# Another order of loads and fills in the first stage of a gated attention and expert kernel on eight cores

## The chip, the cores and the metric

One Trainium2 chip, all 8 cores. Each core computes 4 of the 32 batch entries, with its own copy of the weights, and no core waits for another. The metric is the device time of one execution in microseconds, which is that of the slowest core. Each core has TensorE (PE in the profile; PEld is its weight load), VectorE (DVE), ScalarE (ACT), GpSimd (POOL) and SyncE (SP), each with an instruction queue of its own. Semaphores order the work between them, and DMAs are issued from a queue and run beside it.

## The reference

All values are float32. B is 32, C 64, T 256; there are 8 heads of 8 channels, and 8 experts of 176 hidden units, of which each row uses two.

```python
def attention(x, c):                      # (B, C, T); projections over C
    q, k, v = heads(Wq x + bq), heads(Wk c + bk), heads(Wv c + bv)
    q, k = rotary(q), rotary(k)           # t * cos + swapped(t) * sin, per position and channel of a head
    return Wo (softmax(q k^T / sqrt(8)) v) + bo

def experts(x):                           # rows of length T
    w = softmax over the two largest of x Wg^T, zero elsewhere
    return sum_e w[e] * ((silu(x W1[e]^T) * (x W2[e]^T)) W3[e]^T)

x = x + tanh(g_xattn) * attention(layernorm(x), ctx)
x = x + tanh(g_ffn) * experts(layernorm(x))
```

## The kernel before

The whole kernel is one program of instructions written out by hand for each engine; the order of the calls in the blocks for sync, tensor, scalar, vector and gpsimd is the order of each queue. A core holds its four batch entries as two pairs (`p` is 0 or 1) of 128 rows by 256 positions, in the tiles xt (x) and ct (context). Attention runs over eight groups (`n` from 0 to 7, four per pair) of four heads each.

**Loads.** SP issues every load (lines 234 to 250). The first ten are ct of pair 0, the first two matrices of wp (the projection weights), xt of pair 0, the other three matrices of wp, tab, xt and ct of pair 1, cst, gts and wo. Then come the expert weights, through a ring of four buffers, w_raw. tab holds the cosines and sines of the rotation for all 128 rows and five columns of biases. cst holds the selection matrices, the identity and a row of indices. Sizes: xt and ct 128 KB each per pair, wp 128 and 192 KB, tab 258.5 KB, cst 324 KB.

**First stage.** VectorE fills zeros_b and two of three buffers of kM with zeros, takes the statistics of x (710, 714), and GpSimd works out the inverse root (957, 959), ahead of which stand its own fills of kM and sel_r (995, 996), and behind which stand the fills of vE (999, 1003). VectorE then writes xn (718) and rotates k and q of pair 0 (`rotate`, 721 to 751). For pair 1 ScalarE copies the projections (574, 575) and GpSimd rotates them (961 to 974). TensorE multiplies zeros six times (`warm`, 261), projects k of pair 0, waits for xn, and projects q, k of pair 1 and v (266, 279). ScalarE writes ones into kM (641), copies the selection matrices from cst into the four diagonal blocks of sel_r, which was filled with zeros (567), and then copies and masks.

**A group.** `stack_k` (299) and `stack_q` (308) bring the four heads of a group into the form for the scores, by two matmuls each with sel_r, over all 128 rows. The results are copied out by ScalarE (589, 595) and VectorE (763, `mask_k`). `score` (320) multiplies, VectorE takes row maxima (771, `row_max`), `add_max` (330) adds them, `score_t` (342) forms the transposed scores, ScalarE takes exponentials (608), and `weigh` (357) multiplies them with vE, on 32 columns of the array at a time, side by side. TensorE's queue has the groups interleaved (lines 443 to 533), with `project_q(1, ...)` in the first one. The end is the expert stage, for one pair after the other.

The waits that matter around the change: `stack_k` needs k_rest, sel_ready and, for n = 1, the masks; line 445 needs the load of wo; `copy_sel` needs cst and sel_zeroed; `rotate` on VectorE and GpSimd needs tab; and `inverse_root` needs the statistics.

Of the kernel before, what the change touches and what calls it, by code (L numbers as in the profile page):

```python
# [30 lines left out]
P = 128  # L31
# [23 lines left out]
A_COS, A_SIN, A_BIAS = 0, T, 2 * T  # L55
A_ALL = A_BIAS + 5
# [19 lines left out]
def rope_tables():  # L76
    inv = np.float32(1.0) / np.power(np.float32(10000.0), np.arange(0, KCH, 2, dtype=np.float32) / np.float32(KCH))
    f = np.arange(T, dtype=np.float32)[:, None] * inv.astype(np.float32)[None, :]
    f = np.concatenate([f, f], axis=-1)
    sign = np.where(np.arange(KCH) < KCH // 2, -1.0, 1.0).astype(np.float32)  # L80
    cos = np.tile(np.cos(f).T, (P // KCH, 1))
    sin = np.tile((np.sin(f) * sign).T, (P // KCH, 1))
    return np.concatenate([cos, sin], axis=1).astype(np.float32)
# [18 lines left out]
def build(nc, x, ctx_in, w_proj, table_a, table_c, gates, w_o, w_up, w_down, out):  # L102
# [3 lines left out]
    with ExitStack() as stack:  # L106
# [11 lines left out]
        wp = sb("wp", [P, 5, P])  # L118
        wo = sb("wo", [P, C + 1])
        tab = sb("tab", [P, A_ALL])  # L120
        cosT, sinT = tab[:, A_COS:A_COS + T], tab[:, A_SIN:A_SIN + T]
        bias = [tab[:, A_BIAS + i:A_BIAS + i + 1] for i in range(5)]
# [3 lines left out]
        sel_r = sb("sel_r", [P, 4, GPP, P], F32R)  # L126
# [51 lines left out]
        wp_in = [sem("wp_in0"), sem("wp_in1")]  # L178
        tab_in, cst_in, small_in = sem("tab_in"), sem("cst_in"), sem("small_in")
# [4 lines left out]
        pool_consts, v_zeroed, v_ones, m_zeroed, sel_zeroed, sel_ready = sem("pool_consts"), sem("v_zeroed"), sem("v_ones"), sem("m_zeroed"), sem("sel_zeroed"), sem("sel_ready")  # L184
# [48 lines left out]
        def _(sp):  # L233
            sp.dma_start(ct[:, 0, :], c_d[0]).then_inc(c_in[0], 16)
            sp.dma_start(wp[:, 0:2, :], w_proj[:, 0:2, :]).then_inc(wp_in[0], 16)
            sp.dma_start(xt[:, 0, :], x_d[0]).then_inc(x_in[0], 16)
            sp.dma_start(wp[:, 2:5, :], w_proj[:, 2:5, :]).then_inc(wp_in[1], 16)
            sp.dma_start(tab[:], table_a).then_inc(tab_in, 16)
            sp.dma_start(xt[:, 1, :], x_d[1]).then_inc(x_in[1], 16)
            sp.dma_start(ct[:, 1, :], c_d[1]).then_inc(c_in[1], 16)  # L240
            sp.dma_start(cst[:], table_c).then_inc(cst_in, 16)
# [15 lines left out]
        def _(pe):  # L257
# [5 lines left out]
            def project(i, r, src, to, done):  # L263


                pe.matmul(to[:, r * T:(r + 1) * T], wp[:, 2 * i + r, :], src, start=True, stop=True).then_inc(done, 1)  # L266
# [10 lines left out]
            def project_v(p):  # L277
                for s in range(TC):
                    mm = pe.matmul(pv_bank[:, p * T + s * P:p * T + (s + 1) * P], ct[:, p, s * P:(s + 1) * P], wp[:, 4, :],
# [4 lines left out]
            def stack_k(n):  # L284
# [5 lines left out]
                if n < GPP:  # L290
                    pe.wait_ge(sel_ready, g + 1)
# [6 lines left out]
                for part, src in enumerate((kq_hi, kq_lo)):  # L298
                    mm = pe.matmul(k_stack(n), sel_r[:, 2 + part, g, :], src[:, p, 0, :],  # L299
# [3 lines left out]
            def stack_q(n):  # L303

                p, g = n // GPP, n % GPP
                for part, src in enumerate((kq_hi, kq_lo)):
                    pe.wait_ge(rope[p], 2 * ROPE if p else 2 * ROPE - 2 + part)
                    mm = pe.matmul(stk_bank[n % 2][:, 0:T], sel_r[:, part, g, :], src[:, p, 1, :],
# [123 lines left out]
            warm(WARM_START)  # L432
            pe.wait_ge(wp_in[0], 16)
# [130 lines left out]
        def _(act):  # L564
            def copy_sel(g):
                rows = slice(g * GH * KCH, (g + 1) * GH * KCH)
                nc.scalar.activation(sel_r[rows, :, g, :], cst[rows, C_SEL:C_SEL + 4 * P].rearrange("p (a c) -> p a c", a=4),  # L567
# [66 lines left out]

            act.wait_ge(pool_consts, 1)
# [3 lines left out]
            for j in range(GH):  # L639
                rows = slice(Q * j, Q * j + Q)  # L640
                last = nc.scalar.activation(kM[rows, :, j, :], kM[rows, :, (j + 1) % GH, :].bitcast(F32), ACT.Identity, bias=1.0)
            last.then_inc(k_ones, 1)
            act.wait_ge(cst_in, 16)
            act.wait_ge(sel_zeroed, 1)
            for g in range(GPP):
                copy_sel(g)
# [60 lines left out]
        def _(dve):  # L707
# [172 lines left out]
            dve.wait_ge(tab_in, 16)  # L880
# [206 lines left out]
```

## Time and profile before

| | us |
|---|---|
| median of 3 runs | 90.99 (90.81 to 91.02) |
| profiled execution | 90.66 |
| its span, slowest core (core 4) | 88.5 |
| spans of all cores | 86.3 to 88.5 |
| TensorE busy on core 4 | 75.7 (86%) |
| VectorE busy | 65.9 (74%) |
| ScalarE busy | 46.6 (53%) |
| GpSimd busy | 46.1 (52%) |

The span goes from the first to the last instruction of a core, and the profiled execution's own time is 2.2 us longer. Busy shares are means over stages that differ. The chain that ended last is followed back from the last instruction, at each step to what released it, so it names what was late at each point. An instruction's line in the profile is its line in the program, and "128*32" on a matmul is the part of the array that it uses, rows by columns.

### The profile page before, as it was taken

To read this page: it belongs to the slowest core of one execution; us is meant where nothing else is said; L and a number is where in the kernel's file an instruction comes from. 1 tells how busy PE (TensorE), PEld (TensorE's weight loads), DVE (VectorE), ACT (ScalarE), POOL (GpSimd) and SP (SyncE) were. 2 spreads that over 40 slices of the span, in tenths; PEclk is the share of its full clock that TensorE was granted. 3 is DMA by queue.
4 is the path that set the end of the run, shared out by engine and by line. 5 is a ranking of instruction groups with operands and counts; after the bars stand their busy time and mean duration, and the time that the engine had idled before them with its cause. 6 is when DMAs were issued, how large, how long until landed. Compare 5 with 4: busy or idle time off the path is not lost.

```text
span 88.5 us, 1623 instructions; the slowest of 8 cores (86.3 to 88.5 us)
## 1 busy us (share of the span) xinstructions
PE 75.7 (86%) x536; PEld 59.8 (68%) x537; DVE 65.9 (74%) x154; ACT 46.6 (53%) x101; POOL 46.1 (52%) x55
## 2 busy tenths in 40 slices
PE   4920799656998999999999996699999999999980
PEld 1400689535977776767676553497798999999970
DVE  5427988578678979999999958439999868759430
ACT  6590294491487979776979565332324341034400
POOL 7519258769999999999960039940019300000000
PEclk9996558997599999999999999999999999999999
DMA  0989992000014665455450000000000000001001
GB/s 24 157 211 264 275 310 85 0 0 0 0 15 148 163 171 144 122 120 140 150 158 0 0 0 0 7 0 0 0 0 0 0 7 0 0 0 59 0 0 59
DMA packets 3463, 6.17 MB, mean 70 GB/s; under 512 B 640, under 2 KB 1664, under 8 KB 3456
## 3 DMA queue, kind: packets, MB, share of 16 engines
q1 hardware_dynamic: 3456, 6.08, 25.4%
q8 instruction: 4, 0.07, 0.4%
q14 instruction: 3, 0.02, 0.1%
HBM read 5.82 MB, written 0.26 MB: 69 GB/s over the span
## 4 chain that ended last, share of the span: by engine, by line
PE 68%; DVE 17%; DMA 4%; issue 4%; ACT 2%; POOL 1%; SPq 1%; DVEq 0%; ACTq 0%; POOLq 0%
PE s_bank L320 9%; PE s_bank L379 9%; PE stk_bank L379 9%; PE pv_bank L357 8%; PE st_bank L342 7%; DVE mpl L771 6%; PE pv_bank L426 4%; PE aux L426 4%; DMA xt<-in_x_dram 4%; DVE kM L763 3%; PE st_bank L266 3%; PE st_bank L416 3%; DVE xn L718 2%; PE aux L266 2%; PE stk_bank L330 2%
## 5 line engine op out<-in xcount | busy, mean ns | idle before, releaser
L771 DVE TENSOR_REDUCE mpl<-s_bank 128x2 fp32r<-128x512 f32 x32 | 21.3, 687 | 4.0 <-PE s_bank L320 3.2
L608 ACT ACTIVATE probs<-st_bank 128x512 f32<-128x512 f32 x32 | 18.8, 592 | 5.3 <-PE st_bank L342 5.1
L320 PE MATMUL s_bank<-kM,qS 128*128 128x256 f32 x64 | 14.7, 315 | 3.0 <-DVE mpl L771 2.1
L342 PE MATMUL st_bank<-qM,kM 128*128 128x256 f32 x64 | 14.3, 310 | 0.1
L984 POOL TENSOR_TENSOR wup_lo<-w_raw,wup_hi 128x704 fp32r<-128x704 f32 (+1 forms) x8 | 13.7, 1713 | 0.7
L320 PEld LDWEIGHTS s_bank<-kM,qS 128*128 128x128 f32 x64 | 10.3, 199 | 5.1 <-issue 3.6
L342 PEld LDWEIGHTS st_bank<-qM,kM 128*128 128x128 f32 x64 | 9.8, 193 | 5.6 <-issue 3.1
L957 POOL TENSOR_SCALAR veps<-mv 128x1 f32<-128x1 f32 x4 | 1.0, 242 | 18.0 <-DVE mv L802 14.1
L357 PE MATMUL pv_bank<-probs,vE 128*32 128x256 f32 x128 | 10.0, 390 | 0.0
L763 DVE CAST kM<-stk_bank 24x256 fp32r<-24x256 f32 x16 | 6.8, 425 | 1.1 <-ACT qS L589 0.6
L991 POOL TENSOR_TENSOR wdn_lo<-w_raw,wdn_hi 128x704 fp32r<-128x704 f32 x4 | 6.9, 1718 | 0.3
L633 ACT ACTIVATE hT_hi<-st_bank 128x512 fp32r<-128x512 f32 (+1 forms) x6 | 3.4, 563 | 7.0 <-PE st_bank L416 6.9
L266 PE MATMUL st_bank<-xn,wp 128*128 128x256 f32 x8 | 3.2, 522 | 4.2 <-DVE xn L718 4.2
L595 ACT ACTIVATE kM<-stk_bank 24x256 fp32r<-24x256 f32 x16 | 5.9, 368 | 1.4 <-PE stk_bank L299 1.2
L982 POOL TENSOR_SCALAR wup_hi<-w_raw 128x704 fp32r<-128x704 f32 (+1 forms) x8 | 6.3, 786 | 0.0
L266 PEld LDWEIGHTS st_bank<-xn,wp 128*128 128x128 f32 x8 | 1.8, 256 | 4.9 <-issue 4.7
L867 DVE TENSOR_TENSOR hT_lo<-st_bank,hT_hi 128x512 fp32r<-128x512 f32 (+1 forms) x6 | 3.8, 640 | 1.2 <-ACT hT_hi L633 1.2
L602 ACT ACTIVATE qM<-stk_bank 128x256 fp32r<-128x256 f32 x8 | 3.1, 384 | 3.0 <-PE stk_bank L330 2.9
L567 ACT ACTIVATE sel_r<-cst 32x512 fp32r<-32x512 f32 x4 | 2.5, 627 | 3.9 <-DMA cst<-in_table_c_dram 3.9
L626 ACT ACTIVATE rot_a<-s_bank 128x352 f32<-128x352 f32 x4 | 1.9, 464 | 4.5 <-PE s_bank L379 4.5
L357 PEld LDWEIGHTS pv_bank<-probs,vE 128*32 128x32 f32 x128 | 2.6, 108 | 2.3 <-issue 0.4
L379 PE MATMUL stk_bank<-wup_hi,xT_hi 128*128 128x352 f32 x16 | 4.2, 342 | 0.0
(123 smaller groups left out, 182.1 us busy)
## 6 DMA issues: line engine op xcount, KB each, us to landing
w_raw<-in_w_up_dram SPq DMA_DIRECT2D x6, 352.0 KB, 3.9
w_raw<-in_w_down_dram SPq DMA_DIRECT2D x4, 352.0 KB, 3.1
w_raw<-in_w_up_dram SPq DMA_DIRECT2D x2, 356.0 KB, 7.3
cst<-in_table_c_dram SPq DMA_DIRECT2D x1, 324.0 KB, 6.5
tab<-in_table_a_dram SPq DMA_DIRECT2D x1, 258.5 KB, 5.2
ct<-in_ctx_dram SPq DMA_DIRECT2D x2, 128.0 KB, 3.8
xt<-in_x_dram SPq DMA_DIRECT2D x2, 128.0 KB, 4.5
out_dram<-res SPq DMA_DIRECT2D x2, 128.0 KB, 1.7
```

What stands on the lines that cost most here:

```text
L266: pe.matmul(to[:, r * T:(r + 1) * T], wp[:, 2 * i + r, :], src, start=True, stop=True).then_inc(done, 1)
L320: mm = pe.matmul(s_bank[h % 2][:, t * T:(t + 1) * T], qS[:, n % KBUF, t * P:(t + 1) * P], kM[:, n % KBUF, h, :], start=True, stop=True)
L342: mm = pe.matmul(st_bank[h % 2][:, s * T:(s + 1) * T], kM[:, n % KBUF, h, s * P:(s + 1) * P], qM[:, n % 2, :], start=True, stop=True)
L357: mm = pe.matmul(pv_bank[Q * j:Q * j + Q, 0:T], vE[:, p, s, g * GH + j, :], probs[:, n % 2, j, s, :], start=first, stop=last_one)
L379: mm = pe.matmul(to, a[i](k), b[j](k), start=(first and n == 0 and k == 0), stop=(last and n == 2 and k == KD - 1))
L426: mm = pe.matmul(y_bank[p][:, 0:T], a[:, j % HBUF, i * P:(i + 1) * P], w[:, b0 + i, :], start=(b0 + i == 0 and m == 0), stop=(b0 + i == FC ...
L608: nc.scalar.activation(probs[:, n % 2, h, :, :].rearrange("p s t -> p (s t)"), st_bank[h % 2][:], ACT.Exp, scale=SCALE).then_inc(exp_done, 1)
L763: nc.vector.tensor_copy(kM[rows, n % KBUF, j, :], k_stack(n)[rows]).then_inc(k_masked_v, 1)
L771: nc.vector.tensor_reduce(mpl[:, n % 2, :, Q * h + MROW], s_bank[h % 2][:].rearrange("p (t s) -> p t s", t=TC), AX.X, ALU.max, negate=True ...
L982: nc.gpsimd.tensor_scalar(up_piece(wup_hi, i), load_raw(i), 1.0, 0.0, ALU.mult, ALU.add).then_inc(up_rounded, 1)
L984: nc.gpsimd.tensor_tensor(up_piece(wup_lo, i), load_raw(i), up_piece(wup_hi, i).bitcast(F32), ALU.subtract).then_inc(up_split, 1)
L991: nc.gpsimd.tensor_tensor(dn_piece(wdn_lo, i), load_raw(UP_LOADS + i), dn_piece(wdn_hi, i).bitcast(F32), ALU.subtract).then_inc(dn_split, 1)
```

## The change

x of pair 0 is loaded first. SP then loads the table, the first part of wp, cst, x and context of pair 1, gts and wo. ScalarE's queue issues two loads at its start: the context of pair 0, and the second part of wp. The biases move from the table into wp, between its two parts.

The rotation table shrinks from 128 rows to the 8 that differ, with an 8x128 matrix that repeats them. TensorE multiplies the two after its warm-up, into stk_bank, and ScalarE copies the result into a new tile, turns, between the second and the third of its four fills of kM. VectorE and GpSimd wait for that copy instead of the load, and VectorE also for the first part of wp, where the biases are.

sel_r loses its blocks: it holds the selection matrices as they stand in cst, filled by one copy over 128 rows, and needs no zeros. Each stacking matmul takes only the 32 rows of its group, of sel_r and of the rotated tile. GpSimd's fill of sel_r goes, and its fills of vE move ahead of the inverse root of pair 0.

```diff
-A_COS, A_SIN, A_BIAS = 0, T, 2 * T
-A_ALL = A_BIAS + 5
+A_COS, A_SIN, A_SPREAD = 0, T, 2 * T
+A_ALL = A_SPREAD + P
+BIASES = 5
...
-    cos = np.tile(np.cos(f).T, (P // KCH, 1))
-    sin = np.tile((np.sin(f) * sign).T, (P // KCH, 1))
-    return np.concatenate([cos, sin], axis=1).astype(np.float32)
+    spread = np.tile(np.eye(KCH), (1, P // KCH))
+    return np.concatenate([np.cos(f).T, (np.sin(f) * sign).T, spread], axis=1).astype(np.float32)
...
-        wp = sb("wp", [P, 5, P])
+        wp = sb("wp", [P, 5 * P + BIASES])
+        bias = [wp[:, 2 * P + i:2 * P + i + 1] for i in range(BIASES)]
...
-        tab = sb("tab", [P, A_ALL])
-        cosT, sinT = tab[:, A_COS:A_COS + T], tab[:, A_SIN:A_SIN + T]
-        bias = [tab[:, A_BIAS + i:A_BIAS + i + 1] for i in range(5)]
+        tab = sb("tab", [KCH, A_ALL])
+        turns = sb("turns", [P, 2 * T])
+        cosT, sinT = turns[:, A_COS:A_COS + T], turns[:, A_SIN:A_SIN + T]
...
-        sel_r = sb("sel_r", [P, 4, GPP, P], F32R)
+        sel_r = sb("sel_r", [P, 4, P], F32R)
...
         def _(sp):
-            sp.dma_start(ct[:, 0, :], c_d[0]).then_inc(c_in[0], 16)
-            sp.dma_start(wp[:, 0:2, :], w_proj[:, 0:2, :]).then_inc(wp_in[0], 16)
             sp.dma_start(xt[:, 0, :], x_d[0]).then_inc(x_in[0], 16)
-            sp.dma_start(wp[:, 2:5, :], w_proj[:, 2:5, :]).then_inc(wp_in[1], 16)
             sp.dma_start(tab[:], table_a).then_inc(tab_in, 16)
+            sp.dma_start(wp[:, 0:2 * P + BIASES], w_proj[:, 0:2 * P + BIASES]).then_inc(wp_in[0], 16)
+            sp.dma_start(cst[:], table_c).then_inc(cst_in, 16)
             sp.dma_start(xt[:, 1, :], x_d[1]).then_inc(x_in[1], 16)
             sp.dma_start(ct[:, 1, :], c_d[1]).then_inc(c_in[1], 16)
-            sp.dma_start(cst[:], table_c).then_inc(cst_in, 16)
...
-                if n < GPP:
-                    pe.wait_ge(sel_ready, g + 1)
+                rows = slice(g * GH * KCH, (g + 1) * GH * KCH)
+                if n == 0:
+                    pe.wait_ge(sel_ready, 1)
...
-                    mm = pe.matmul(k_stack(n), sel_r[:, 2 + part, g, :], src[:, p, 0, :],
+                    mm = pe.matmul(k_stack(n), sel_r[rows, 2 + part, :], src[rows, p, 0, :],
...
-                    mm = pe.matmul(stk_bank[n % 2][:, 0:T], sel_r[:, part, g, :], src[:, p, 1, :],
+                    mm = pe.matmul(stk_bank[n % 2][:, 0:T], sel_r[rows, part, :], src[rows, p, 1, :],
...
             warm(WARM_START)
+            pe.wait_ge(tab_in, 16)
+            pe.matmul(stk_bank[0][:], tab[:, A_SPREAD:A_SPREAD + P], tab[:, 0:2 * T], start=True, stop=True).then_inc(tab_spread, 1)
             pe.wait_ge(wp_in[0], 16)
             project_k(0, st_bank[0])
...
-            def copy_sel(g):
-                rows = slice(g * GH * KCH, (g + 1) * GH * KCH)
-                nc.scalar.activation(sel_r[rows, :, g, :], cst[rows, C_SEL:C_SEL + 4 * P].rearrange("p (a c) -> p a c", a=4),
+            def copy_sel():
+                nc.scalar.activation(sel_r[:], cst[:, C_SEL:C_SEL + 4 * P].rearrange("p (a c) -> p a c", a=4),
                                      ACT.Identity).then_inc(sel_ready, 1)
...
+            act.dma_start(ct[:, 0, :], c_d[0]).then_inc(c_in[0], 16)
+            act.dma_start(wp[:, 2 * P + BIASES:], w_proj[:, 2 * P + BIASES:]).then_inc(wp_in[1], 16)
             act.wait_ge(pool_consts, 1)
...
             for j in range(GH):
                 rows = slice(Q * j, Q * j + Q)
+                if j == 2:
+                    act.wait_ge(tab_spread, 1)
+                    nc.scalar.activation(turns[:], stk_bank[0][:], ACT.Identity).then_inc(tab_copied, 1)
...
             act.wait_ge(cst_in, 16)
-            act.wait_ge(sel_zeroed, 1)
-            for g in range(GPP):
-                copy_sel(g)
+            copy_sel()
...
             norm_x(0)
-            dve.wait_ge(tab_in, 16)
+            dve.wait_ge(tab_copied, 1)
+            dve.wait_ge(wp_in[0], 16)
             rotate()
...
             nc.gpsimd.memset(kM[:, KBUF - 1].bitcast(F32), 0.0).then_inc(k_zeroed, 1)
-            nc.gpsimd.memset(sel_r[:].bitcast(F32), 0.0).then_inc(sel_zeroed, 1)
-            pool.wait_ge(pool_consts, 1)
-            inverse_root(0, ln1, root1, mv, veps, rstd)
             nc.gpsimd.memset(vE[:], 0.0).then_inc(v_zeroed, 1)
             pool.wait_ge(v_zeroed, 1)
             pairs = vE[:].rearrange("p n t (a s j) q -> p (n t a) s j q", s=SLOTS, j=GH)
             for i in range(SLOTS):
                 last = nc.gpsimd.memset(pairs[:, :, i, :, SLOTS * KCH + i], 1.0)
             last.then_inc(v_ones, 1)
+            pool.wait_ge(pool_consts, 1)
+            inverse_root(0, ln1, root1, mv, veps, rstd)
...
-            pool.wait_ge(tab_in, 16)
+            pool.wait_ge(tab_copied, 1)
             inverse_root(1, ln1, root1, mv, veps, rstd)
```

## Rows read from the trace of the kernel before

**Rows 1.** Span and mean granted clock of three of the eight cores.

```profile
core 0: 88.1 us, clock 0.981
...
core 2: 86.3 us, clock 0.980
...
core 4: 88.5 us, clock 0.942
```

**Rows 2.** Chain that ended last, core 4, first stage: start us, us, what.

```profile
9.30 2.04 PE st_bank L266 x4
11.35 1.71 PE aux L266 x4
13.05 1.45 PE pv_bank L279 x8
...
16.57 0.71 PE s_bank L320 x4
```

**Rows 3.** Timeline, core 4: start us, busy us, engine, line, operation [idle before].

```profile
0.73 0.38 SPq L234 DMA_DIRECT2D ct<-in_ctx_dram  x1
...
4.00 0.43 SPq L241 DMA_DIRECT2D cst<-in_table_c_dram  x1
...
5.56 0.43 DVE L710 BATCH_NORM_STATS2 stats<-xt 128x6 f32<-128x256 f32 x1 [2.29 <-DMA xt<-in_x_dram]
...
7.21 1.80 POOL L999 MEMSET vE<- 128x2048 f32 x1
7.29 1.86 DVE L718 TENSOR_SCALAR xn<-xt,mv,rstd 128x256 f32<-128x256 f32 x1 [1.09 <-POOL rstd L959]
...
9.08 0.47 DVE L725 SCALAR_TENSOR_TENSOR rot_a<-st_bank,tab 128x256 f32<-128x256 f32 x1
...
13.51 0.41 DVE L718 TENSOR_SCALAR xn<-xt,mv,rstd 128x256 f32<-128x256 f32 x1
...
15.20 0.88 DVE L763 CAST kM<-stk_bank 24x256 fp32r<-24x256 f32 x2
...
17.08 1.29 DVE L771 TENSOR_REDUCE mpl<-s_bank 128x2 fp32r<-128x512 f32 x2 [1.00 <-PE s_bank L320]
```

**Rows 4.** Windows of core 4: stretch, length, busy by engine, granted clock, DMA share, GB/s.

```profile
10.00:12.00 2.00, 2.00 (x7) 1.55 (x6) 1.64 (x5) 1.41 (x3) 0.73 (x1) 0.50 1.01 297
28.00:32.00 4.00, 4.00 (x39) 2.90 (x39) 3.30 (x6) 3.52 (x9) 3.83 (x4) 1.00 0.50 109
44.00:48.00 4.00, 4.00 (x40) 2.98 (x38) 3.78 (x9) 3.43 (x9) 1.68 (x1) 1.00 0.32 92
```

**Rows 5.** The page, parts 5 and 6: an ACT group, and DMA issues to landing.

```profile
L608 ACT ACTIVATE probs<-st_bank 128x512 f32<-128x512 f32 x32 | 18.8, 592 | 5.3 <-PE st_bank L342 5.1
...
cst<-in_table_c_dram SPq DMA_DIRECT2D x1, 324.0 KB, 6.5
tab<-in_table_a_dram SPq DMA_DIRECT2D x1, 258.5 KB, 5.2
```

**Rows 6.** The tile ct of core 4: from issue to landing, first and second load.

```profile
DMA to landing us min/median/max: 2.5/3.8/5.1
```

**Rows 7.** The tile wp of core 4, in the same way.

```profile
DMA to landing us min/median/max: 2.5/3.7/4.8
```

**Rows 8.** Timeline of core 0: first projections of k.

```profile
3.94 2.08 PE L266 MATMUL st_bank<-ct,wp 128*128 128x256 f32 x4
```

**Rows 9.** Timeline of core 2: projections of v.

```profile
12.05 1.05 PE L279 MATMUL pv_bank<-wp,ct 128*128 128x128 f32 x8
```

**Rows 10.** Timeline of core 4: first projections of k.

```profile
3.71 1.16 PE L266 MATMUL st_bank<-ct,wp 128*128 128x256 f32 x4
```

**Rows 11.** Chain that ended last, core 4, in the loop: start us, us, what.

```profile
28.69 0.24 PE st_bank L342 x2
28.93 0.57 PE pv_bank L357 x8
29.50 0.44 PE st_bank L342 x2
```

More of the change, by code:

```diff
@@ L178, in build @@
         wp_in = [sem("wp_in0"), sem("wp_in1")]
+        tab_spread, tab_copied = sem("tab_spread"), sem("tab_copied")
         tab_in, cst_in, small_in = sem("tab_in"), sem("cst_in"), sem("small_in")
@@ L182, in build @@
         stored = sem("stored")
-        pool_consts, v_zeroed, v_ones, m_zeroed, sel_zeroed, sel_ready = sem("pool_consts"), sem("v_zeroed"), sem("v_ones"), sem("m_zeroed"), sem("sel_zeroed"), sem("sel_ready")
+        pool_consts, v_zeroed, v_ones, m_zeroed, sel_ready = sem("pool_consts"), sem("v_zeroed"), sem("v_ones"), sem("m_zeroed"), sem("sel_ready")
         k_zeroed, k_ones, ident_ready, tanh_g, gates_ready = (
@@ L263, in project @@
             def project(i, r, src, to, done):
-                pe.matmul(to[:, r * T:(r + 1) * T], wp[:, 2 * i + r, :], src, start=True, stop=True).then_inc(done, 1)
+                at = (2 * i + r) * P + (BIASES if i else 0)
+                pe.matmul(to[:, r * T:(r + 1) * T], wp[:, at:at + P], src, start=True, stop=True).then_inc(done, 1)
             def project_k(p, to):
@@ L278, in project_v @@
                 for s in range(TC):
-                    mm = pe.matmul(pv_bank[:, p * T + s * P:p * T + (s + 1) * P], ct[:, p, s * P:(s + 1) * P], wp[:, 4, :],
+                    mm = pe.matmul(pv_bank[:, p * T + s * P:p * T + (s + 1) * P], ct[:, p, s * P:(s + 1) * P], wp[:, 4 * P + BIASES:],
                                    start=True, stop=True)
@@ L305, in stack_q @@
                 p, g = n // GPP, n % GPP
+                rows = slice(g * GH * KCH, (g + 1) * GH * KCH)
                 for part, src in enumerate((kq_hi, kq_lo)):
                     pe.wait_ge(rope[p], 2 * ROPE if p else 2 * ROPE - 2 + part)
-                    mm = pe.matmul(stk_bank[n % 2][:, 0:T], sel_r[:, part, g, :], src[:, p, 1, :],
+                    mm = pe.matmul(stk_bank[n % 2][:, 0:T], sel_r[rows, part, :], src[rows, p, 1, :],
                                    start=(part == 0), stop=(part == 1), skip_group_check=True)
@@ L1046 @@
             w_proj[b, :, n, b, :] = w.T
-    w_proj = w_proj.reshape(P, 5, P)
+    w_proj = w_proj.reshape(P, 5 * P)
     biases = _np.stack([_np.concatenate([v, v]) for v in (bk, bk[swap], bq, bq[swap], bo)], axis=1)
-    table_a = _np.concatenate([rope_tables(), biases], axis=1)
+    w_proj = _np.concatenate([w_proj[:, :2 * P], biases, w_proj[:, 2 * P:]], axis=1)
+    table_a = rope_tables()
     w_o = _np.zeros((GH, Q, C + 1), w_out.dtype)
```

## Prediction

> **What bounds the kernel now.** I read the table of cores first. The program ends when its slowest core does: core 4 takes 88.5 us, core 0 88.1, and core 2, with the same work, 86.3 [rows 1]. Then the chain that ended last, in order of time. It has two parts. Up to the first scores at 16.57 us [rows 2] it is a start of waits for loads and of work done once. After that it is the loop over eight groups, then the expert stage, on TensorE nearly all the way. A first stage that ends earlier therefore moves everything behind it, as long as the loop itself stays as long as it is.
>
> Within the start, the timeline shows three things. x lands so late that its statistics begin at 5.56 us [rows 3]: it was the third load. The normalisation xn takes 1.86 us, while the same operation for the second pair takes 0.41; the slow one begins 0.08 us after the memset of vE (1.80 us) on GpSimd and ends 0.14 us after it [rows 3]. So the memset holds VectorE for 1.45 us. Then TensorE works through q, the second k, and v in 2.04 + 1.71 + 1.45 us [rows 2], where the window from 10 to 12 us shows a granted clock of 0.50, the 1.2 GHz level [rows 4]; it had waited for xn with nothing to do. Core 2 does v in 1.05 us at the other level [rows 9].
>
> Last, who is late in the loop: from 28 to 32 us TensorE is busy 4.00 of 4.00 us and VectorE 3.30; from 44 to 48 us VectorE has risen to 3.78 [rows 4]. TensorE is thus the bound of the middle groups and has no slack for anything that is added there.
>
> **The change, part by part.** Time is counted on core 4, to the first row maximum, which begins at 17.08 us [rows 3].
>
> x and the memset. The first load of before is issued at 0.73 us and lands 2.5 us later, at 3.2 [rows 3, 6]. x takes that place, with ct beside it from the ScalarE queue. I put it at 3.4, between 3.2 and the landing of the second load, 1.16 + 2.5 = 3.7 [rows 7]. Statistics, moments and inverse root took 7.29 - 5.56 = 1.73 us [rows 3], so xn begins at 5.1. GpSimd's queue now has kM, vE and the ones ahead of the inverse root. vE takes 1.80 for 2048 columns, so kM's 1024 take 0.9 from 0.7 on, and vE is done at 3.4, the ones by 3.7, before the root is asked for at 4.1. Nothing holds VectorE then, and xn takes 0.41: ready at 5.6 instead of 9.15.
>
> The projection weights. This is the new late load. Before, 128 KB had landed at 3.2, 576 KB (second part of wp, issued at 2.10) at 2.10 + 4.8 = 6.9, 1090 KB (ct of pair 1, issued at 3.53) at 3.53 + 5.1 = 8.6, and 1414 KB (cst) at 4.00 + 6.5 = 10.5 [rows 3, 5 to 7]. In the new order x, 20 KB of table and 134 KB of wp stand in SP's queue, and as much of ScalarE's runs beside them. If both share what the DMA engines move, wp's first part is complete after 564 KB, at 6.8; if only its own queue counts, after 282 KB, interpolated at 4.6 (between 3.2 and x's landing at 5.5). I take 6.2, nearer to the shared end, since x of before, with 384 KB at its landing, was there at 5.5 only. So k of pair 0, at 3.71 before, starts 2.5 us later, and q, which waited for xn, is no longer what waits.
>
> The rotation table. 258.5 KB become 20 KB [rows 5]; what is added is on the way to VectorE's rotation. The spreading matmul has as many columns as the two projections of k, 1.16 us on core 4, 2.08 on core 0 [rows 8, 10]; the copy is like the 128x512 exponential out of PSUM, 0.59 us [rows 5]. With the table at 4.0 (bounds 3.3 and 4.6, by the loads around it), it is there at 5.8 to 6.7, hidden behind the wait for wp; if wp came at 4.6, it would be the later one. The matmul stands ahead of k on TensorE, and ScalarE's wait for it has only the last two fills of kM behind it, 1.7 us, needed after 14 us: nothing. ScalarE's two DMA issues, 0.38 and 0.43 us by SP's, delay its table load, hidden by the wait for kM's memset that it had anyhow.
>
> VectorE's work from the first product (9.08) to the end of the key masks (16.08) is 7.0 us, of which 0.55 were waits: 6.45 us [rows 3]. k is ready at 6.2 + 1.6 = 7.8 (between the two prices above), so the first maximum can begin at 7.8 + 6.45 = 14.25, say 14.4. TensorE's branch: it now waits for ct of pair 1, complete after 1182 KB, at 9.1 by the same line. Then k 0.9 (the 1.71 halved), v 1.05 [rows 9], bias 0.2, and the 1.86 us from stacking to score that I read off the chain (14.71 to 16.57 [rows 2]), plus 0.5 to the maximum: 13.6 at the high clock, 14.9 at the low one. TensorE is busy almost from 1.2 us on now, so I expect the high level, and VectorE as what is late. sel_r by one copy (0.6 instead of four of 0.6) and cst earlier: ScalarE was not late by them, nothing. **Start: 17.08 to 14.4, -2.7 us** (bounds: -3.4, if wp lands with its own queue and TensorE's branch decides; -1.5, if wp lands at 7.0 and k takes 2.08).
>
> The stacking matmuls. They keep their columns but use 32 rows of the array instead of 128. Before has no matmul with fewer rows; the nearest rows are those of pv_bank, which use 32 columns. The score pair takes 0.24 us before them and 0.44 behind them [rows 11]. I price a change of form at that 0.20 us per group, bounds 0 (if rows are unlike columns) and 0.40 (paid going in and coming out). It counts where TensorE is the bound, stacks 2 to 6, **5 x 0.20 = +1.0 us** (0 to +3.2 if all eight pay 0.40).
>
> The Trainium skill, "TensorEngine Tiling (Array Packing)", section "Tiling Modes", says that a change of tiling mode, other than of the tile alone, drains TensorE. By it the stacks pay as pv_bank does; without it the term is 0 and the sum 88.0. The same skill, "DMA: Bandwidth & Descriptors", section "Issuing engines are not separate DMA queues", has DMAs of all issuers interleave on the same 16 engines; by it wp's first part is at the 564 KB end, 6.8, and the sum 0.6 higher; by the other end the start gains up to 0.7 more.
>
> Sum: 88.5 - 2.7 + 1.0 = 86.8 of span; the profiled execution took 90.66 for 88.5, so 2.2 lie outside, and the time is **89.0 us**. The median of the runs is 90.99, 0.3 above that execution, which I leave as it is.
>
> **Rivals.** A, slower: the form changes cost 0.40 at each of eight stacks, 3.2 us, and the start gains its middle, 2.1: 90.7 + 1.1 = 91.8. For it: TensorE has no slack at 28 to 32 us [rows 4]. Against it: towards 44 us VectorE is nearly as late and would hide part. It decides from 0.34 us a stack on, if the start gives 2.7. B, new wait: wp lands at 7 and TensorE is cold, so the start gives only 1.5: 90.7 - 1.5 + 1.0 = 90.2. For it: the load behind two others took to 6.9 before [rows 7], and core 0 had the slow k even straight after the warm-up [rows 8]. C, the form change costs nothing (or the program keeps the old form): 90.7 - 2.7 = 88.0, down to 87.3 with the full start. For it: rows and columns of the array need not behave alike. In all of them a granted clock that falls once more behind the first maxima, as on core 4, adds or saves near 1 us; cores 2 and 4 differ by such falls [rows 1].
>
> **How the numbers follow.** Forecast 0.45 (88.2 to 89.8), A 0.15, B 0.20, C 0.20. The range takes in C down to 87.4 and B, with the lower edge of A: 87.4 to 91.0. A measurement of this kernel can tell about 0.3%, so faster means below 90.7: the forecast, C and most of B, 0.79; the same, up to 91.3, the rest of B and a corner of A, 0.06; slower, A, 0.15.
>
> **What would show it.** xn at about 5.1 us with 0.41 us; vE's memset over before it. k waiting for wp at 5.5 to 6.8 us, and the second k for ct at about 9. First row maximum at 14.4 (13.7 to 15.6). Stack matmuls of form 32*128 and the pairs behind them at 0.44 instead of 0.24. The loop, from the first maximum to the end, 71.4 us before, about 1 us longer. I am wrong if the loop is no longer than before (C), or over 2 us longer (A), or if wp is there before 5 us.

## The result, and the profile after

| us | before | after |
|---|---|---|
| median | 91.0 (90.81 to 91.02) | 94.28 (94.14 to 95.07) |
| profiled execution | 90.66 | 94.17 |
| its span, slowest core | 88.5 (core 4) | 92.0 (core 0) |
| spans of all cores | 86.3 to 88.5 | 88.5 to 92.0 |

The changed kernel is slower: ratio 1.0385 (1.031 to 1.0459). 89.0 us was predicted, and the range ended at 91.0. As before, 2.2 us lie outside the span. In some executions one die shows a lower granted clock and the time is longer: the ratios and the times of the experiments below leave these out. The table of cores (span, mean granted clock) answers to [rows 1]:

```profile
core 0: 92.0 us, clock 0.926
core 1: 88.6 us, clock 0.981
...
core 4: 88.5 us, clock 0.958
```

Core 0 alone would explain the slowest core, but all eight are above 88.4 us, where before they lay between 86.3 and 88.5. Cores 1, 5 and 7 are alike in the way the whole span goes, and so are 2, 4 and 6.

The first stage, by the chain that ended last (start us, us, what), answers to [rows 2]:

```profile
1.17 2.77 DMA tab<-in_table_a_dram
...
3.97 2.07 PE stk_bank L437 x2
6.04 2.00 PE st_bank L267 x4
...
8.47 1.71 PE st_bank L267 x4
...
14.87 0.71 PE s_bank L323 x4
```

and by the timeline of core 0, to [rows 3]:

```profile
0.73 0.38 SPq L236 DMA_DIRECT2D xt<-in_x_dram  x1
...
1.18 2.74 PE L261 MATMUL s_bank<-zeros_b 128*128 128x512 bf16 x6 [1.18 <-DVE zeros_b L881]
...
1.58 0.35 SPq L238 DMA_DIRECT2D wp<-in_w_proj_dram  x1
1.64 1.81 POOL L1004 MEMSET vE<- 128x2048 f32 x1
...
3.85 0.43 DVE L717 BATCH_NORM_STATS2 stats<-xt 128x6 f32<-128x256 f32 x1 [0.58 <-DMA xt<-in_x_dram]
...
5.59 0.41 DVE L725 TENSOR_SCALAR xn<-xt,mv,rstd 128x256 f32<-128x256 f32 x1 [1.09 <-POOL rstd L967]
...
5.97 2.08 PE L267 MATMUL st_bank<-ct,wp 128*128 128x256 f32 x4
...
8.19 0.48 DVE L732 SCALAR_TENSOR_TENSOR rot_a<-st_bank,wp,turns 128x256 f32<-128x256 f32 x1 [2.19 <-PE st_bank L267]
...
15.38 1.29 DVE L778 TENSOR_REDUCE mpl<-s_bank 128x2 fp32r<-128x512 f32 x2 [0.79 <-PE s_bank L323]
```

Much of the plan is visible. x is the first load, its statistics begin at 3.85 (before at 4.85 on core 0, at 5.56 on core 4), vE's fill is over at 3.45, and xn takes 0.41 us instead of 1.86, from 5.59. The projection k follows at 5.97. But TensorE is not fast: k takes 2.08 us on all eight cores (5.85 to 6.56 is where it begins). The chain goes from the table's load through the spreading matmul to k and q, and on with almost no break to the first scores. The first row maximum begins at 15.38, on the other cores between 14.77 and 15.74; before it was between 15.68 and 17.08. So the start is about 1.3 us shorter on core 0 (16.64 before).

From there to the end of the span core 0 takes 92.0 - 15.38 = 76.6 us. Before it took 71.4 on core 4 [rows 1, 3]. The loss is all behind the first maximum, and larger than 3.5 us. The page's busy times and groups answer to [rows 5]: TensorE has risen from 75.7 to 83.8 us, while the exponential costs the same.

```profile
PE 83.8 (91%) x539; PEld 64.2 (70%) x539; DVE 65.3 (71%) x154; ACT 46.1 (50%) x99; POOL 44.3 (48%) x54
...
L612 ACT ACTIVATE probs<-st_bank 128x512 f32<-128x512 f32 x32 | 18.9, 596 | 6.9 <-PE st_bank L345 6.7
```

The chain in the loop answers to [rows 11], first in a stretch at the lower level of the clock, then at the higher one:

```profile
22.01 0.72 PE stk_bank L301 x2
22.73 0.43 PE stk_bank L311 x2
23.16 0.72 PE s_bank L323 x2
...
34.32 0.43 PE stk_bank L301 x2
34.75 0.24 PE stk_bank L311 x2
34.99 0.43 PE s_bank L323 x2
```

L301 and L311 are the stacks of k and q, L323 the pair of scores behind them. A change of form is the step from matmuls on all 128 rows of the array to matmuls on 32, or back. At the high level a pair of matmuls of this size takes 0.24 us; here the first pair of the stack takes 0.43, and the pair that comes behind it 0.43. The change of form is paid twice, 0.2 us going in and 0.2 coming out. At the low level it is 0.72 against 0.43, 0.29 each time.

The windows of TensorE on core 0 answer to [rows 4] (stretch, length, busy us and instructions, granted clock, DMA share, GB/s):

```profile
4.00:8.00 4.00, 4.00 (x7) 1.00 0.85 177
20.00:24.00 4.00, 4.00 (x17) 0.50 0.00 0
28.00:32.00 4.00, 4.00 (x20) 0.50 0.50 146
44.00:48.00 4.00, 4.00 (x36) 1.00 0.02 5
```

The same view of core 1:

```profile
28.00:32.00 4.00, 4.00 (x38) 1.00 0.55 164
52.00:56.00 4.00, 2.43 (x25) 1.00 0.00 0
56.00:60.00 4.00, 4.00 (x22) 0.57 0.02 4
```

On core 0 the granted clock is 0.50, the 1.2 GHz level, from about 19 to about 32 us, with TensorE busy all the time: 20 instructions from 28 to 32 us, where core 1 at 1.00 does 38 and core 4 did 39 before [rows 4]. Before, such a stretch on core 0 ran from about 20 to 24 us and was then over. Sorted by where the low stretch lies, the eight cores of after are:

| cores | low from, to (about) | first maximum | from there to the end |
|---|---|---|---|
| 1, 5, 7 | none before 56 us, then 56 to 60 | 15.46 to 15.74 | 73.0 |
| 2, 4, 6 | 19.5 to 26.5 | 14.77 to 15.14 | 73.7 |
| 3 | 20.5 to 30.5 | 15.45 | 74.5 |
| 0 | 18.5 to 32 | 15.38 | 76.6 |
| before, all | none, or about 20 to 24 | 15.68 to 17.08 | 70.6 to 71.5 |

Two things are to be explained, then: about 2 us that all cores lose, and low stretches of 7 to 14 us where there were shorter ones. One caution on the first window of core 0: it shows 1.00 while k and the spreading matmul run at the duration of the low level. In the first stage I therefore go by the durations, and in the loop, where both agree, by the granted clock too.

### The profile page after: what moved, and what is told of

Its sections match the earlier page's. It is cut to its first block, busy times and chain, and to the rows that moved or that the text cites. A ratio compares the mean times of both kernels' runs of the same rounds, so it can differ in the third digit from the quotient of the medians.

```text
span 92.0 us, 1621 instructions; the slowest of 8 cores (88.5 to 92.0 us)
## 1 busy us (share of the span) xinstructions
PE 83.8 (91%) x539; PEld 64.2 (70%) x539; DVE 65.3 (71%) x154; ACT 46.1 (50%) x99; POOL 44.3 (48%) x54
## 4 chain that ended last, share of the span: by engine, by line
PE 84%; DVE 6%; DMA 3%; ACT 2%; issue 1%; SPq 0%; DVEq 0%; ACTq 0%
PE s_bank L323 12%; PE st_bank L345 12%; PE pv_bank L360 10%; PE stk_bank L382 9%; PE s_bank L382 9%; PE st_bank L267 5%; PE aux L429 4%; PE pv_bank L429 4%; PE stk_bank L301 4%; DMA tab<-in_table_a_dram 3%; PE st_bank L419 3%; PE stk_bank L333 2%; PE stk_bank L437 2%; PE stk_bank L311 2%; PE aux L267 2%; DVE mpl L778 2%
## 5 line engine op out<-in xcount | busy, mean ns | idle before, releaser
L323 PE MATMUL s_bank<-kM,qS 128*128 128x256 f32 x64 | 16.6, 354 | 2.2 <-DVE mpl L778 1.7
L345 PE MATMUL st_bank<-qM,kM 128*128 128x256 f32 x64 | 15.7, 337 | 0.0
L345 PEld LDWEIGHTS st_bank<-qM,kM 128*128 128x128 f32 x64 | 11.2, 221 | 5.9 <-issue 3.4
L323 PEld LDWEIGHTS s_bank<-kM,qS 128*128 128x128 f32 x64 | 11.8, 226 | 4.3 <-issue 2.5
L360 PE MATMUL pv_bank<-probs,vE 128*32 128x256 f32 x128 | 10.5, 405 | 0.0
L261 PE MATMUL s_bank<-zeros_b 128*128 128x512 bf16 x7 | 3.4, 628 | 1.2 <-DVE zeros_b L881 1.2
L593 ACT ACTIVATE qS<-stk_bank 128x256 fp32r<-128x256 f32 x8 | 3.1, 385 | 2.6 <-PE stk_bank L311 2.5
L382 PE MATMUL s_bank<-wup_hi,xT_hi 128*128 128x352 f32 (+1 forms) x16 | 4.1, 335 | 0.0
## 6 DMA issues: line engine op xcount, KB each, us to landing
wp<-in_w_proj_dram SPq DMA_DIRECT2D x1, 130.5 KB, 3.9
```

What stands on the lines that cost most here:

```text
L323: mm = pe.matmul(s_bank[h % 2][:, t * T:(t + 1) * T], qS[:, n % KBUF, t * P:(t + 1) * P], kM[:, n % KBUF, h, :], start=True, stop=True)
L345: mm = pe.matmul(st_bank[h % 2][:, s * T:(s + 1) * T], kM[:, n % KBUF, h, s * P:(s + 1) * P], qM[:, n % 2, :], start=True, stop=True)
L360: mm = pe.matmul(pv_bank[Q * j:Q * j + Q, 0:T], vE[:, p, s, g * GH + j, :], probs[:, n % 2, j, s, :], start=first, stop=last_one)
L382: mm = pe.matmul(to, a[i](k), b[j](k), start=(first and n == 0 and k == 0), stop=(last and n == 2 and k == KD - 1))
```

## The experiments

The theory for the first set was: the narrow stacks (32 rows of the array) cost the change of form, 0.40 us a group, and also leave TensorE at the low level for longer. The rival: the loads, or TensorE's earlier idle pause, bring the clock down, and the stacks only pay their 0.40.

**Full rows, all else of the change kept.** sel_r has its diagonal blocks and GpSimd's zero fill again, that fill behind the inverse root.

```diff
-sel_r[rows, 2 + part, :], src[rows, p, 0, :]
+sel_r[:, 2 + part, g, :], src[:, p, 0, :]
...
+nc.gpsimd.memset(sel_r[:].bitcast(F32), 0.0).then_inc(sel_zeroed, 1)   # behind inverse_root(0, ...)
```

> The changed kernel with the stacking matmuls of before (all 128 rows, four blocks in sel_r, filled with zeros by GpSimd behind the inverse root, and four copies by ScalarE). Theory 1, the 32-row stacks cost the time: the pair of score matmuls behind a stack is back at 0.24 us (0.43 after the change), a low stretch of TensorE's clock from about 19 us on lasts some 3.4 us as before, not 7 to 13, and the slowest core ends at 86.5 to 87.5 us, the time at about 89. Rival, the earlier start only shifted work so that the clock falls for longer: the pairs are at 0.24, but low stretches of 7 us and more remain, and the time is 91 to 92.

89.34 us (89.03 to 90.08), ratio 0.9832 (0.9774 to 0.989). The spans are 84.8 to 86.8, and from the first maximum to the end the cores take 70.4 to 71.0. The chain in the loop, on core 3:

```profile
25.84 0.23 PE stk_bank L300 x2
26.08 0.23 PE stk_bank L309 x2
26.31 0.24 PE s_bank L321 x2
...
29.94 0.24 PE stk_bank L300 x2
```

Nothing is left of the change of form, and no low stretch on any core is longer than before. 94.28 to 89.34: the narrow stacks cost 4.9 us, and the rest of the change gains 1.6. One part of it is lost again here: sel_r's fill now stands beside xn, which takes 1.86 us as before (5.27 to 7.13 on core 0). There it costs nothing, since k is done at 8.1 only; where k is fast, as on core 2 (done at 6.85), q waits for xn.

**Narrow stacks alone, in the kernel before.** Only sel_r's form, its copy and the two lines of the stacks, from the same diff.

```diff
-mm = pe.matmul(k_stack(n), sel_r[:, 2 + part, g, :], src[:, p, 0, :],
+mm = pe.matmul(k_stack(n), sel_r[rows, 2 + part, :], src[rows, p, 0, :],
```

> The kernel before with the 32-row stacks alone (sel_r as one copy of the matrices, no zeros), loads and fills as before. Theory 1: 0.4 us more per stack and longer low stretches of the clock, on a start that is not earlier: 94 to 96. Rival, the clock is low for long because of the earlier start: only eight times 0.4 us at most, 91 + 3 = 93.5 to 94, and low stretches of 3.4 us as before.

94.78 us in the one execution that can be compared, 3.8 above the kernel before beside it (90.95). The profiled one took 95.19. Two lines of its table of cores:

```profile
core 1: 89.1 us, clock 0.981
...
core 5: 92.3 us, clock 0.908
```

The granted clock is low for about 7 us on cores 0, 2, 4, 6 and 7, for 14 on core 5, and on 1 and 3 not before 56 us. The execution of 94.78 shows the same: its mean granted clock is 0.908 on two cores, where no core of the kernel before is ever below 0.942. So the long stretches come with the narrow stacks and need none of the new loads: the rival falls. The size of the loss rests on one execution.

**The change of form by itself.** Full rows again, plus one product on 32 rows and 128 columns, whose result nothing uses, behind each stack of k from the third group on.

```diff
                 mm.then_inc(k_stacked, 1)
+                if n >= 2:
+                    pe.matmul(aux[:, 0:128], zeros_b[0:32, 0:P], zeros_b[0:32, 0:128], start=True, stop=True)
```

> The previous-but-one kernel (full rows, new loads), plus behind each of stacks 2 to 7 one bf16 matmul of 128 columns on 32 rows, which computes nothing that is used. It has the changes of form without taking rows from any stack. If what costs is the change of form, the pair behind it is at 0.43 again, and the loop about 6 x 0.4 us longer than with full rows alone: 91.4. If the long low stretches of the clock come with the changes of form, they are here too, and it is 92 to 94; if they come with the stacks' fewer rows, low stretches stay at 3.4 us. If neither, it costs its own 0.1 us each: 89.6.

90.88 us (90.42 to 91.72), 1.5 above full rows. The chain, on core 1:

```profile
28.68 0.23 PE stk_bank L300 x2
28.90 0.16 PE aux L304
29.06 0.44 PE stk_bank L311 x2
29.50 0.24 PE s_bank L323 x2
```

One product of 0.16 us costs 0.16 + 0.20 in the chain, as the full pair behind it takes 0.44. Six of them would be 2.2 us by this row; 1.5 arrive. Each group has as many changes of form as with narrow stacks, one in and one out, but low stretches stay short, but for one of 6.8 us on core 4. So the long ones don't come with the change of form as such: a single narrow product in a group doesn't keep the clock down as four do.

**The pause filled, on full and on narrow rows.** Six zero products over all 128 rows between the scores of the first group and those of the second, where TensorE waits and after which the low stretches begin.

```diff
             score(0, 3)
+            warm(6, aux)
             score(1, 0)
```

> Full rows and new loads, plus six bf16 products with zeros in TensorE's queue between the scores of the first group and those of the second, where TensorE waits 1.7 us for VectorE. If that gap is what lets the clock fall at about 19 to 20 us, no core shows a low stretch there, all cores have a mean granted clock of 0.98 or more, and the time is 0.8 to 1 us below that of full rows alone: about 88. If not, it is the same or, at the low clock, up to 1 us slower, since six products take 2.6 us then.

> The changed kernel itself (32-row stacks) with six bf16 products with zeros in TensorE's 1.7 us gap between the first and second group's scores. With full rows this fill left no core at the low clock in the loop. If the loss of the change is 0.4 us per stack plus what the long low stretches cost, the low stretches go and only the stacks' part is left: about 89.4 + 2.2 to 3.2 = 91.6 to 92.6. If the 32-row stacks lower the clock by themselves, low stretches of 7 us and more come back later in the loop and it stays at 94.

On narrow rows the fill gives 91.4 us (90.92 to 91.86), ratio 1.0029 to the kernel before. Against 94.28 without it, 2.9 us are back, and the windows of core 0 show why:

```profile
20.00:24.00 4.00, 3.78 (x24) 1.00 0.00 0
28.00:32.00 4.00, 4.00 (x36) 1.00 0.46 137
```

Its chain, for what is then left:

```profile
27.30 0.43 PE stk_bank L301 x2
27.72 0.23 PE stk_bank L311 x2
27.96 0.43 PE s_bank L323 x2
...
31.81 0.42 PE stk_bank L301 x2
```

This chain is of core 7. The stacks still pay 0.2 + 0.2. From one stack to the next it is 31.81 - 27.30 = 4.51 us, with full rows 29.94 - 25.84 = 4.10. That is 0.4 for each group, and 27.8 us instead of 26.0 from the second stack to the eighth on core 0 of the two kernels with the filled pause. Part of it is given back: from 44 to 56 us the kernel with full rows has pauses on TensorE, and from the first maximum to the end the cores without a low stretch in that time take 71.2 to 71.7 us with narrow and 69.7 to 70.7 with full rows, 1.0 apart by their means. The medians differ by 91.4 - 89.4 = 2.0 us; the mean span over all cores and runs, less moved by one late core, by 87.5 - 86.1 = 1.4. In the same way the fill is worth 2.9 us by the medians and 89.5 - 87.5 = 2.0 by the mean spans. On core 0, the slowest of the changed kernel, it is more: 76.6 us behind the first maximum with the low stretch, 71.2 with the pause filled.

On full rows the fill gives 89.4 us, the same as without. I had expected a gain, as its low stretches at 20 us are gone too. But it isn't so that no core is low in the loop, as I wrote when I expected the result on narrow rows. The windows of its core 2 say where they went:

```profile
20.00:24.00 4.00, 3.69 (x26) 1.00 0.27 70
48.00:52.00 4.00, 2.44 (x25) 1.00 0.02 4
52.00:56.00 4.00, 4.00 (x23) 0.57 0.00 0
```

At 48 to 52 us TensorE has long pauses (busy 2.44 of 4; 2.84 on the same core without the fill), and the clock falls behind them. Cores 2, 3 and 7 have such a late low stretch and take 71.5 to 71.9 us behind their first maximum, the other five 69.7 to 70.7. Cores 1, 5 and 7 of the changed kernel show the same, at 56 to 60 us. By the means a late low stretch costs 1.3 us. The early one that the fill removes costs less, 0.4 in the kernel with full rows (71.0 on the five cores with it, 70.4 to 70.9 on the three without) and 0.8 in the kernel before (71.4 for 70.6). So the fill takes away a cheap low stretch, and a dearer one comes on three cores; that fits the slowest core gaining nothing.

**64 rows.** Stacks on the 64 rows that hold the group's 32.

```diff
-rows = slice(g * GH * KCH, (g + 1) * GH * KCH)
+rows = slice(g // 2 * 64, g // 2 * 64 + 64)
```

> New loads, stacks on 64 rows: sel_r in blocks of two groups, zeros and four copies as with full rows. Each stack still changes the form of the array in and out, but twice as many rows of it are used. If a change of form costs 0.2 us each way whatever the rows, the pair behind a stack is at 0.43 and the loop 2 to 3 us longer than with full rows. If the long low stretches of the clock come with the number of rows in use, they are between: some of 3.4 us, fewer of 7; then the time is 91.5 to 92.5. If they come with any change of form, they are as long as with 32 rows: 94.

92.13 and 92.35 us. The pair behind the stack takes 0.43, as with 32 rows: the change of form costs as much. Five cores have low stretches of 7 to 10 us, where 32 rows gave five of 7 to 14. In time it lies between narrow and full rows, 2 us below the changed kernel, but on two executions, and by the mean spans of the cores only 0.5 below it (89.0 and 89.5). So 64 rows don't cure it, and whether they are better than 32 stays open.

**Products on few rows and the clock.** If the rows are what keeps the level low, zero products on 32 rows ahead of q must leave it low where the same ones on 128 rows bring it up or hold it up. Both kernels are the one before, with seven instead of one in front of q; in the second all warm-up products use 32 rows, the six that open the program and two in the loop too.

```diff
-WARM_START, WARM_Q, WARM_FIRST = 6, 1, 1
+WARM_START, WARM_Q, WARM_FIRST = 6, 7, 1
...
-pe.matmul(to[:], zeros_b[:, 0:P], zeros_b[:], start=True, stop=True)
+pe.matmul(to[:], zeros_b[0:32, 0:P], zeros_b[0:32], start=True, stop=True)     # second kernel only
```

> The kernel before with seven products with zeros instead of one between the projections of k and of q, which fill 1.5 to 3 us of TensorE's wait for xn. Theory: what the new loads gain in the start is mostly TensorE's clock in q, second k and v (5.2 us at the low, 2.9 at the high level), since TensorE no longer stands still for 3 to 4 us. Then these take 3 us on most cores here too and the slowest core gains 1.5 us or more: 89 to 89.5. Rival: the gain is from the order of loads and fills itself; then 90.9 as before, or 0.3 more where the products are in the way.

> The kernel before with seven warm-up products ahead of q, as in the earlier experiment, but every warm-up product on 32 rows of the array instead of 128. With 128 rows all eight cores had the first q projection at the high clock (1.10 us for the pair), and k of pair 0 below 1.9 us on four of eight. If a matmul on few rows does less to bring the clock up, q is at 2.04 us on most cores here and k at 2.08 on all; if only changes of form or idle time count, q is at 1.10 us on all or nearly all again.

Timeline of core 0 with the products on 128 rows:

```profile
5.47 1.67 PE L261 MATMUL s_bank<-zeros_b 128*128 128x512 bf16 x7
...
9.12 1.10 PE L266 MATMUL st_bank<-xn,wp 128*128 128x256 f32 x4 [1.98 <-DVE xn L718]
```

and on 32 rows:

```profile
1.18 2.74 PE L261 MATMUL s_bank<-zeros_b 32*128 32x512 bf16 x6 [1.18 <-DVE zeros_b L874]
...
3.85 2.08 PE L266 MATMUL st_bank<-ct,wp 128*128 128x256 f32 x4
...
5.85 3.16 PE L261 MATMUL s_bank<-zeros_b 32*128 32x512 bf16 x7
...
9.23 2.05 PE L266 MATMUL st_bank<-xn,wp 128*128 128x256 f32 x4 [0.22 <-DVE xn L718]
```

The seven products take 1.67 us (0.24 each) on 128 rows and 3.16 (0.45 each) on 32. On 128 rows the clock was thus up on core 0 before the seven began. q behind them takes 1.10 us on all eight cores in the first kernel, although TensorE stood still for 1.98 us in between, and 2.04 to 2.08 on all eight in the second, although TensorE was busy there almost without a break from 1.18 us on. This is the cleanest test of the cause: with the same thirteen products and the same columns, 32 rows leave the clock at the low level. In the second kernel it comes up in k of pair 1 or in v on seven cores, behind q's matmuls on all rows.

In time the first gave 91.17 us, ratio 1.0 (0.9958 to 1.0041), where I had expected a gain: its first maxima are earlier (15.3 to 16.6), but the slowest core, 88.7, has two low stretches, at 21 to 24 and at 55 to 58 us. The second gave 92.42 in its one comparable execution, against 90.8. That is not q's doing, which is at the low level in the kernel before too (2.04 on core 4): six cores take 86.8 to 87.6, and the slowest, core 5 with 90.2, has low stretches at 20.5 to 27.5 and at 58 to 62 us.

**The spreading matmul over 128 rows, or none.** In the first kernel the table has 24 rows of zeros more and GpSimd fills another 96, so that the matmul is of full form; in the second the table is loaded with its 128 rows, behind the first part of wp. Both with full-row stacks.

```diff
-        tab = sb("tab", [KCH, A_ALL])
+        tab = sb("tab", [P, A_ALL])
...
+            nc.gpsimd.memset(tab[32:64], 0.0).then_inc(tab_zeroed, 1)
+            nc.gpsimd.memset(tab[64:128], 0.0).then_inc(tab_zeroed, 1)
```

```diff
-            pe.wait_ge(tab_in, 16)
-            pe.matmul(stk_bank[0][:], tab[:, A_SPREAD:A_SPREAD + P], tab[:, 0:2 * T], start=True, stop=True).then_inc(tab_spread, 1)
```

> Full rows and new loads, with the spreading matmul over 128 rows: the table is loaded as 32 rows, 24 of them zero, and the other 96 are filled with zeros by GpSimd ahead of its other fills. If the 8-row matmul keeps the clock from rising, k of pair 0 is at 1.1 us on most cores here, against 13 of 56 in the runs so far that had it, and the time is 88.3 to 88.9. If rows do not matter there, k stays at 2.08 on most and the time at about 89.4.

> Full rows and new loads, but the rotation table as 128 rows from memory behind wp's first part, with no spreading matmul and no copy. k can start at 5.2 to 5.6 us when wp lands, not at 5.9 to 7.4; but 238 KB more stand ahead of cst, x and context of pair 1 (0.9 us at 270 GB/s), and the rotation waits for the table, at about 7.5. If the spread is worth its matmul, this is slower by 0.3 to 1 us (89.6 to 90.3); if it costs more than it saves, faster (88.5 to 89).

Over 128 rows k is at the high level (1.13 us) on two cores and takes 1.91 on three; with the 8-row matmul it is at the high level on three in the kernel with full rows, and on none in the changed one. So k itself gains next to nothing. k of pair 1 takes 1.03 on seven of eight, where with full rows alone it is at 1.03 to 1.2 on six. The time is 88.58 and 89.33 us: no gain that can be told from full rows alone (89.03 to 90.08), and xn now stands at 6.2 behind the fills. Without the spread, k takes 1.13 on five of eight cores, and the time is 89.58 (89.19 to 89.69). The small table and its matmul neither cost nor gain anything that shows.

**The parts of the new first stage.** The fills alone in the order of after, in the kernel before; all loads from SP's queue; the fill of mpl moved ahead of VectorE's rotation; and full spread, filled pause and early mpl together. The last three have full-row stacks.

```diff
+            nc.gpsimd.memset(vE[:], 0.0).then_inc(v_zeroed, 1)       # fills alone: vE and its ones ahead of the root
             inverse_root(0, ln1, root1, mv, veps, rstd)
+            nc.gpsimd.memset(sel_r[:].bitcast(F32), 0.0).then_inc(sel_zeroed, 1)
...
+            sp.dma_start(ct[:, 0, :], c_d[0]).then_inc(c_in[0], 16)  # one queue
...
             norm_x(0)
+            nc.vector.memset(mpl[:].bitcast(F32), 0.0).then_inc(m_zeroed, 1)   # early mpl
```

> The kernel before with GpSimd's fills alone in another order: kM, vE and its ones, the inverse root, and sel_r's zeros last. If the fill of vE held VectorE's xn by 1.45 us, something has to hold it still, since sel_r's zeros now run beside it: xn 1.86 us again, and sel_r's copies wait for cst anyhow. Then no change, 90.9. If what holds VectorE is vE's fill alone, xn takes 0.41, q starts 1.45 us earlier, and it is 89.6.

> Full rows and the new order, but all loads from SP's queue: x, the 8-row table, ct, wp's first and second part, cst, and so on. If two queues only save the 0.9 us in which SP issues two more loads, and the DMA engines move the same bytes in the same time, wp's first part lands at 3.9 to 4.5 instead of 5.5 (it is no longer beside its second part), k starts 0 to 0.3 us earlier behind the spread, and the time is the same within 0.3 us. If two queues bring x and ct sooner, xn begins 0.3 to 1 us later here, hidden behind k. Slower only if cst and ct of pair 1 are late: 89.6 to 90.

> Full rows and new loads, and VectorE's fill of mpl moved ahead of the rotation, where it waits 2 us for k. On the cores that end last the chain goes through that fill behind the second xn. If VectorE's queue is what is late there, it is 0.4 to 0.5 us faster than full rows alone, about 88.9; if TensorE's branch is next to it, under 0.2 us.

> The same with the six products in the loop's first gap and with the fill of mpl ahead of the rotation. If the first stage is at the high clock, VectorE's queue is what is late and the fill of mpl counts: 0.5 us below the kernel with the 128-row spread alone, 88. If the clock stays low there, 89.3 as with each of them by itself.

The fills alone give 90.77 us, ratio 0.9991 (0.9959 to 1.0023): xn still takes 1.86, now under sel_r's fill. One queue gives 89.05 (88.68 to 89.99) and early mpl 89.46 (88.56 to 89.63), both within the range of full rows alone; of the second I had expected 0.4 to 0.5. All together give 89.43 (88.95 to 89.51), although k of pair 1 and v are at the high level on all eight cores; 88 was expected for that. What gains the 1.6 us is therefore neither the second queue nor the fills nor the small table. What is left is the order of the loads, x first and cst ahead of pair 1; no run has that alone. Versions with full-row stacks can't be told apart: the plain one takes 89.34, 1.7% less than before (1.1 to 2.3).

## Why the prediction was wrong

The sum was 88.5 - 2.7 + 1.0 = 86.8; the span is 92.0. Of the 5.2 us between them 4.2 are behind the first maximum (76.6 for 72.4) and 1.0 in the start.

**The step that failed: the price of the narrow stacks, "a change of form at that 0.20 us per group ... 5 x 0.20 = +1.0 us".** Two things are wrong with it. The larger is a mechanism that was in neither the sum nor a rival: narrow products leave the clock down. That is 94.28 - 91.4 = 2.9 us (2.0 by the mean spans), and on the slowest core 76.6 against 71.2, more than the whole miss of 4.2 there. The fill shows the price, and the products on 32 rows show the cause. I had looked at the granted clock only as something that "falls once more behind the first maxima" and "adds or saves near 1 us", the same for every variant, and never asked whether the change would alter how it comes back up.

The second is the size of what was in the sum. I took one change per group, from the row in which the pair behind the values is slow, and let the way in be free. The chain shows 0.2 going in and 0.2 coming out, my own outer bound. The count of five groups was not what failed: with the pause filled, core 0 loses 1.8 us from the second stack to the eighth. In time it is 2.0 us (91.4 against 89.4), or 1.4 by the mean spans, in which late low stretches have a share; on cores without one it is 1.0, since the pauses behind give the rest back. That this is the number of the forecast is luck, twice the price with half of it returned.

The Trainium skill, "TensorEngine Tiling (Array Packing)", section "Tiling Modes", has TensorE drain at a change of mode, and the trace agrees (0.43 for 0.24, twice per stack). The prediction cited this rule and then applied it one way only. The Trainium skill, "TensorE: Matmul & The Clock Gate", section "Why this matters for your kernels", says that a single matmul over 32 rows takes as long as one over 128. That also agrees for the instruction itself, since the products on 32 and on 128 rows that open the two kernels, both at the low level, take the same 2.74 us. It is the neighbours and the clock that pay.

**Rival A** was nearest: 0.40 at each of eight stacks, its decision point passed, and "over 2 us longer" is what the loop was. Its price of 3.2 us was above what the form costs (2.0 at most) and below what form and clock cost together (4.9). With a chance of 0.15 and 91.8 us it didn't reach 94.28, and it came near for a reason that it did not have, the clock.

**The start, "17.08 to 14.4".** By its steps, on core 0:
- x, moments, xn: statistics at 3.85 (x at 3.4 was predicted), xn at 5.59 with 0.41 us (5.1, 0.41). Right, 0.5 late on core 0; on the eight cores xn begins at 5.0 to 5.9.
- k waits to 6.2: it begins at 5.97, on all cores between 5.85 and 6.56. Right in time, but on core 0 not by its reason. wp's part (130.5 KB, not the 134 of the sum, which hardly moves it), issued at 1.58, was there 3.9 us later, at 5.5; what ended last was the spreading matmul, 2.07 us at the low level, which I had put at nothing, "hidden behind the wait for wp". It sticks out by 0.5 us there.
- k takes 1.6, TensorE "busy almost from 1.2 us on now, so I expect the high level": wrong. k took 2.08 everywhere, and q, k of pair 1 and v 1.91, 1.91 and 1.11 on core 0. Busy it was, but that didn't bring the high level, and the matmul of 8 rows in the middle can't be the whole reason: with one of 128 rows in its place k was at the high level on two of eight cores only. What decides it in the first stage stays open.
- VectorE's 6.45 us of work: 15.38 - 0.79 - 8.19 = 6.40. Right, but VectorE then waited 0.79 us for the scores, since TensorE's branch was late. The prediction had that branch wait for ct of pair 1 until 9.1; ct landed at 8.7, and k of pair 1 began at 9.97, right behind q.

Together 8.19 instead of 7.8, 6.40 for 6.6, and 0.79 more: 15.38 instead of 14.4. With full rows the new first stage is worth 1.6 us of time, close to rival B's 1.5. What B named as its reason, a late wp, was only true on some cores; its other half, a TensorE at the low level, was.

**Put at nothing, and no cost showed:** ScalarE's two issues and the second queue (one queue gives the same), and the moved fills. The one copy of sel_r has no run of its own. Form and pair durations ("32*128", 0.44 behind the stack) came as listed under what would show it.

## What to carry to other kernels

Here, cutting a matmul to the rows of the array that hold data saved no time and wasn't free: it cost a change of form on both sides, and with such products in every group TensorE stayed at its lower clock for longer. Where the bound is TensorE, pad to all 128 rows with zeros. With narrow matmuls, filling the pause after which the clock falls gave back 2.9 us; with full rows it gave nothing. And measure the parts of a change one by one: here 1.6 us of gain stood beside 4.9 of loss.

## What the runs showed of the hardware that I had not expected

- Thirteen zero products on 32 rows leave the clock low (q 2.04 to 2.08 us on eight of eight cores) where on 128 rows q is at the high level (1.10 on eight of eight). In the loop 64 rows still had low stretches of 7 to 10 us on five cores. Nothing between 64 and 128 rows was tried.
- The change of form costs 0.2 us at the high level, 0.29 at the low one, each way, and for 64 rows the same as for 32.
- VectorE's xn is held for as long as GpSimd's fill beside it runs. With half of the fill, on the 64-row kernel, the timeline of core 0 shows

```profile
4.99 0.95 POOL L1015 MEMSET sel_r<- 128x1024 f32 x1
5.08 1.01 DVE L728 TENSOR_SCALAR xn<-xt,mv,rstd 128x256 f32<-128x256 f32 x1 [1.09 <-POOL rstd L970]
```

so xn is 0.41, 1.01 or 1.86 us by a fill of none, 1024 or 2048 columns.
- Low stretches come back: with the one at 20 us filled away, another appeared at 52 to 60 us on some cores, behind TensorE's pauses there. It costs about 1.3 us where the early one costs 0.4 to 0.8. What decides on which cores it falls stays open.
